# Half projections of q ahead of the output projection of their step, with VectorE's add behind the second maximum

## The chip, the cores and the metric

The kernel runs on the 8 NeuronCores of one Trainium2 chip, one image of the batch on each core, with the same program and no exchange between cores. The metric is the device time of the slowest core, in microseconds (us), lower is better.

## What is computed

Two attention layers, one after the other, on x of shape (8, 512, 32, 32): 8 images, 512 channels, 1024 pixels. The reference, cut to what matters:

```python
# layer 0
xn = group_norm(x2, gn_w, gn_b)                      # 32 groups
qkv = einsum('oc,bct->bot', qkv_w, xn) + qkv_b
q, k, v = split into 8 heads of 64 channels
weight = softmax(einsum('bct,bcs->bts', q * scale, k * scale))
h = einsum('oc,bct->bot', proj_w, a) + proj_b        # a = weight applied to v
x = (x2 + h) / sqrt(2)
# layer 1: the same without the norm, and out = attention(x) + x
```

All in float32. The kernel keeps the precision of the projections by splitting x and the weights into a rounded part (HI) and the rest (LO), and sums three products.

## The kernel before

Each engine has its own instruction list, written out by hand in one block of `build`; the engines meet at semaphores. There is no scheduler: the order in the code is the order in which each engine works.

A layer is 32 *steps*. A step is one pair of heads (of four pairs, p) and one block of 128 queries (of eight), with two *units*, one for each head: u = 2 * step and 2 * step + 1. For a unit TensorE makes the scores (128 x 1024, line 344) in one of three PSUM slots, VectorE their row maximum (line 571), ScalarE the exponential with its row sum (line 454), VectorE the reciprocal of that sum (line 576), GpSimd the scaling (line 750), and VectorE a transpose in squares of 32 (line 587). After every fourth unit, a *quarter*, SyncE issues 16 DMAs (line 265) that put the squares into their places for the attention product.

On TensorE *block s* means what the loop at line 426 does for step s: the scores of step s + 1, and then the items that `schedule` has put into `steps[layer][s]`. An item is one of

- `("q" or "k", pair, half)`: a half projection, twelve matmuls of 512 columns (line 312). ScalarE empties it (line 462) into the q or k of the pair;
- `("v", two, n)`: part of the projection of v (line 326), emptied by ScalarE (line 470);
- `("pv", p, quarter)`: the attention product of a quarter (line 375), emptied by ScalarE (lines 479, 480);
- `("proj", p, quarter, part)`: the output projection of a quarter, half of the channels, six matmuls of 256 columns (line 390). VectorE adds it to the result in SBUF (line 597).

All items share two small PSUM banks, `ps_small0` and `ps_small1`, which `group_banks` deals out alternately in the order of the items. TensorE waits for a bank to be emptied before it fills it again (`start_small`, line 281).

The first scores of a pair need all of k and the first half of q; its fifth need the second half of q. Scores of step s + 1 are in block s, so q(2,0) is wanted by block 15, q(2,1) by block 19, q(3,0) by block 23. `scores` waits for them through `emptied` (line 288): only where the item is still the last one in its bank.

On the other engines step s works on what block s - 1 left: VectorE and ScalarE in step s + 1 look at the items of block s under the name `before`. ScalarE takes the first input item between the two exponentials, the others behind the second. VectorE's step is, in lines 710 to 723:

```python
maxima(layer, 2 * step)
inverse(layer, 2 * step - 1); turn(layer, 2 * step - 2)
for key in projections: add_projection(layer, key)
maxima(layer, 2 * step + 1)
inverse(layer, 2 * step); turn(layer, 2 * step - 1)
```

Of the kernel before, what the change touches and what calls it, by code (L numbers as in the profile page):

```python
# [33 lines left out]
def schedule(layer):  # L34

    items = [[] for _ in range(STEPS)]
    for p in range(PAIRS):
        for quarter in range(4):
            step = 8 * p + 2 * quarter + 5
            for part in range(2):  # L40
                if step + 2 + part < STEPS - 1:
                    items[step + 2 + part].append(("proj", p, quarter, part))
    for step, item in ((0, ("v", 0, 1)), (1, ("v", 0, 2)), (1, ("v", 0, 3)), (2, ("k", 1, 0)),
# [3 lines left out]
        items[step].append(item)  # L47
    for p in range(PAIRS):
        for quarter in range(4):
            step = 8 * p + 2 * quarter + 5  # L50
            if step < STEPS - 1:
                items[step].append(("pv", p, quarter))
    return items
# [18 lines left out]
def group_banks():  # L72

    order = [(0, ("norm", "mean")), (0, ("norm", "var")), (0, FIRST_K), (0, FIRST_Q), (0, SECOND_K)]
    for layer in range(LAYERS):
        order += [(layer, key) for key in BETWEEN]
        order += [(layer, key) for step in schedule(layer) for key in step]
        order += [(layer, key) for key in END_A + END_B + END_C]
        if layer + 1 < LAYERS:
            order += [(layer + 1, FIRST_K), (layer + 1, FIRST_Q), (layer + 1, SECOND_K)]  # L80
    return {key: n % 2 for n, key in enumerate(found for found in order if found[1][0] != "turn")}


def build(nc, x, w, b, gn, pb, y):
# [9 lines left out]
    with ExitStack() as ctx:  # L94
# [78 lines left out]

        bank = group_banks()
        steps = [schedule(layer) for layer in range(LAYERS)]
        KINDS = "qkvo"
        halves = [slice(0, HALF), slice(HALF, T)]
# [58 lines left out]
        def quarter_cols(quarter):  # L236

            return slice(quarter * 256, (quarter + 1) * 256)
# [39 lines left out]
        def _(pe):  # L278
# [36 lines left out]
            def project_v(layer, key):  # L315

                _, two, n = key
                if n == 0:

                    pe.wait_ge(w_ready["v"], 2).then_inc(w_ready["v"], -2)  # L320
                out = start_small(layer, key)
                terms = [(wl, xl, k) for k in K_ORDER for wl, xl in ((HI, HI), (LO, HI), (HI, LO))]
                for i in range(2):
                    pixels = slice((2 * n + i) * P, (2 * n + i + 1) * P)
                    for m, (wl, xl, k) in enumerate(terms):
                        last = nc.tensor.matmul(out[:, i * 256:(i + 1) * 256], xs[:, xl, k, pixels], wv[:, wl, k, :], start=m == 0, stop=m == len(terms) - 1)  # L326
                last.then_inc(to_act, 1)
# [234 lines left out]
        def _(dve):  # L562
            def own(instruction):

                instruction.then_inc(dve_own, 1)
                dve.wait_ge(dve_own, 1).then_inc(dve_own, -1)

            def maxima(layer, u):

                dve.wait_ge(scores_ready, 1).then_inc(scores_ready, -1)  # L570
                nc.vector.tensor_reduce(neg_max[:, u % 2:u % 2 + 1], ps_s[(2 * layer * STEPS + u) % SLOTS][:], AX_X, ALU.max, negate=True).then_inc(max_ready, 1)  # L571

            def inverse(layer, u):

                dve.wait_ge(exp_done, 2 * layer * STEPS + u + 1)
                nc.vector.reciprocal(row_inv[:, u % 8:u % 8 + 1], row_sum[:, u % 2:u % 2 + 1]).then_inc(inv_ready, 1)  # L576

            def turn(layer, u):

                if u >= 4 * SHUFFLED:  # L580
                    return
                g = layer * QUARTERS + u // 4
                if u % 4 == 0 and g > 2:

                    dve.wait_ge(landed[(g - 3) % 2], landings(g - 3))
                dve.wait_ge(probs_ready, 2 * layer * STEPS + u + 1)
                done = nc.vector.transpose(blocks[g % 3][:, :, :, u % 2, u // 2 % 2, :].rearrange("p t c i -> p c t i"), probs_of(layer, u).rearrange("p (c t i) -> p c t i", t=4, i=QUAD))  # L587
                if u % 4 == 3:
                    done.then_inc(blocks_ready, 1)

            def add_projection(layer, key):

                _, p, quarter, part = key
                n = bank[layer, key]
                dve.wait_ge(to_dve, 1).then_inc(to_dve, -1)  # L595
                at = acc[:, 2 * part:2 * part + 2, quarter_cols(quarter)]
                add = nc.vector.tensor_tensor(at, ps_m[n][:].rearrange("p (c q) -> p c q", c=2), at, ALU.add)  # L597
                if p == PAIRS - 1 and quarter in ((1, 2, 3) if layer + 1 == LAYERS else (1, 2)):
                    own(add)
                    dve.sem_inc(small_free[n], 1)  # L600
                    dve.sem_inc(acc_done, 2)
                else:
                    add.then_inc(small_free[n], 1)
# [6 lines left out]
            def take(layer, key):  # L610
                if key[0] == "proj":
                    add_projection(layer, key)
                elif key[0] == "turn":
                    keep_turned(layer, key[1])
# [57 lines left out]
            def split_hi(half, c):  # L672

                dve.wait_ge(x_ready[late(c)], 1).then_inc(x_ready[late(c)], -1)
                nc.vector.tensor_copy(xs[:, HI, c, halves[half]], acc[:, c, halves[half]]).then_inc(x_hi, 1)

            def rest_x(layer, half, c, source):

                dve.wait_ge(x_hi, hi_count(layer, half, c))
                nc.vector.tensor_tensor(xs[:, LO, c, halves[half]], source[:, c, halves[half]], xs[:, HI, c, halves[half]].bitcast(F32), ALU.subtract).then_inc(x_split[half][1], 1)  # L680
# [28 lines left out]
            for layer in range(LAYERS):  # L709
                before = []  # L710
                for step in range(STEPS):
                    projections = [key for key in before if key[0] == "proj"]
                    maxima(layer, 2 * step)
                    if step:
                        inverse(layer, 2 * step - 1)
                        turn(layer, 2 * step - 2)
                    for key in projections:
                        add_projection(layer, key)
                    maxima(layer, 2 * step + 1)
                    inverse(layer, 2 * step)  # L720
                    if step:
                        turn(layer, 2 * step - 1)
                    before = steps[layer][step]
                inverse(layer, 2 * STEPS - 1)
                for key in before + END_A:
                    take(layer, key)
                if layer + 1 < LAYERS:
                    for c in range(KC):
                        split_hi(0, c)
                    for c in range(KC // 2, KC):  # L730
                        rest_x(layer + 1, 0, c, acc)
                for key in END_C:
                    take(layer, key)
                if layer + 1 < LAYERS:
                    for c in range(KC):
                        split_hi(1, c)
                    for c in range(KC // 2, KC):
                        rest_x(layer + 1, 1, c, acc)
# [116 lines left out]
```

## Time and profile before

| | us |
|---|---|
| median of 3 runs | 495.32 |
| lowest, highest | 494.28, 495.69 |
| the profiled execution | 495.4 |
| span of its slowest core (7), first to last instruction | 493.7 |
| spans of the 8 cores | 487.8 to 493.7 |
| TensorE busy, core 7 | 450.3 (91%) |
| VectorE | 372.1 (75%) |
| ScalarE | 252.4 (51%) |
| GpSimd | 220.9 (45%) |

The busy time of an engine is the union of its instructions; waiting isn't in it. In the rows below PE is TensorE, PEld its weight loads, DVE VectorE, ACT ScalarE, POOL GpSimd, SP SyncE; a q behind the name (ACTq) is the engine's instruction sequencer. L344 is line 344 of the kernel. A timeline row has its start, its duration, the operation, and in brackets how long the engine sat idle before it and what ended that. Rows of the timeline that merge several instructions show their count; matmul ends are modelled, and the last matmul of one group overlaps the first of the next by a little.

### The profile page before, as it was taken

To read this page: it belongs to the slowest core of one execution; us is meant where nothing else is said; L and a number is where in the kernel's file an instruction comes from. 1 tells how busy PE (TensorE), PEld (TensorE's weight loads), DVE (VectorE), ACT (ScalarE), POOL (GpSimd) and SP (SyncE) were. 2 spreads that over 40 slices of the span, in tenths; PEclk is the share of its full clock that TensorE was granted. 3 is DMA by queue.
4 is the path that set the end of the run, shared out by engine and by line. 5 is a ranking of instruction groups with operands and counts; after the bars stand their busy time and mean duration, and the time that the engine had idled before them with its cause. 6 is when DMAs were issued, how large, how long until landed. Compare 5 with 4: busy or idle time off the path is not lost. (4 is left out here: it accounts for less than half of the span.)

```text
span 493.7 us, 8504 instructions; the slowest of 8 cores (487.8 to 493.7 us)
## 1 busy us (share of the span) xinstructions
PE 450.3 (91%) x2756; PEld 293.5 (59%) x2756; DVE 372.1 (75%) x496; ACT 252.4 (51%) x437; POOL 220.9 (45%) x211
## 2 busy tenths in 40 slices
PE   0389999999999999988999999999999999988995
PEld 0257767666565565544876766666656566544584
DVE  4675776888888885888765577688888888788842
ACT  1535565555545554544543556555544555354464
POOL 1542454545544552654332445554554554345321
PEclk9999999999999999988999999999999999998899
DMA  8400588997978897888700058779787777477763
GB/s 187 112 1 1 118 192 169 207 211 167 206 176 186 168 212 160 198 182 196 161 2 1 22 145 202 178 177 224 186 201 172 171 185 176 115 176 168 177 172 106
DMA packets 32171, 76.08 MB, mean 154 GB/s; under 512 B 10112, under 2 KB 11136, under 8 KB 32128
## 3 DMA queue, kind: packets, MB, share of 16 engines
q1 hardware_dynamic: 28384, 68.73, 59.1%
q10 hardware_dynamic: 3744, 6.82, 7.6%
q8 instruction: 22, 0.36, 0.3%
q14 instruction: 21, 0.17, 0.1%
HBM read 10.51 MB, written 2.10 MB: 26 GB/s over the span
## 5 line engine op out<-in xcount | busy, mean ns | idle before, releaser
L750 POOL TENSOR_SCALAR probs<-probs,row_inv 128x1024 f32<-128x1024 f32 x120 | 134.7, 1123 | 210.0 <-POOLq L749 108.8
L571 DVE TENSOR_REDUCE neg_max<-ps_scores 128x1 f32<-128x1024 f32 x128 | 155.2, 1213 | 85.1 <-DVEq L570 84.6
L454 ACT ACTIVATE probs<-ps_scores,neg_max 128x1024 f32<-128x1024 f32 x120 | 134.3, 1119 | 137.6 <-ACTq L450 137.1
L587 DVE STREAM_TRANSPOSE probs_blocks<-probs 128x1024 f32<-128x1024 f32 x120 | 146.8, 1223 | 0.0
L344 PE MATMUL ps_scores<-k_heads,q_heads 64*128 64x512 f32 x512 | 132.0, 635 | 14.4 <-ACT probs L454 7.4
L375 PE MATMUL ps_small<-probs_t,v_pixels 128*64 128x256 f32 x1024 | 117.4, 383 | 0.8 <-PEq L284 0.8
L375 PEld LDWEIGHTS ps_small<-probs_t,v_pixels 128*64 128x64 f32 x1024 | 72.8, 137 | 36.1 <-issue 1.6
L344 PEld LDWEIGHTS ps_scores<-k_heads,q_heads 64*128 64x128 f32 x512 | 45.2, 189 | 66.1 <-issue 47.3
L390 PEld LDWEIGHTS ps_small<-o_hi,w_o 128*128 128x128 f32 x256 | 44.6, 193 | 41.9 <-issue 41.9
L390 PE MATMUL ps_small<-o_hi,w_o 128*128 128x256 f32 x256 | 62.9, 310 | 1.2 <-PEq L284 1.1
L312 PE MATMUL ps_small<-xs,w_k 128*128 128x512 f32 x192 | 50.0, 409 | 7.1 <-DVE xs L669 6.0
L597 DVE TENSOR_TENSOR acc<-ps_small,acc 128x512 f32<-128x512 f32 x64 | 42.4, 663 | 12.9 <-DVEq L595 12.7
L326 PEld LDWEIGHTS ps_small<-w_v,xs 128*128 128x128 f32 x384 | 47.0, 191 | 6.2 <-issue 6.1
L326 PE MATMUL ps_small<-w_v,xs 128*128 128x256 f32 x384 | 49.0, 285 | 0.0
L312 PEld LDWEIGHTS ps_small<-xs,w_k 128*128 128x128 f32 x192 | 36.2, 195 | 19.0 <-DVE xs L669 7.4
L312 PE MATMUL ps_small<-xs,w_q 128*128 128x512 f32 x192 | 46.8, 393 | 0.0
L312 PEld LDWEIGHTS ps_small<-xs,w_q 128*128 128x128 f32 x192 | 35.3, 188 | 10.0 <-issue 3.0
L390 PE MATMUL ps_small<-o_lo,w_o 128*128 128x256 f32 x128 | 36.6, 286 | 0.0
L766 POOL TENSOR_TENSOR o_lo<-o_sum,o_hi 128x256 fp32r<-128x256 f32 x32 | 24.0, 749 | 15.2 <-POOLq L765 15.2
L390 PEld LDWEIGHTS ps_small<-o_lo,w_o 128*128 128x128 f32 x128 | 24.9, 195 | 0.0
L454 ACT ACTIVATION_READ_ACCUMULATOR probs<-ps_scores,neg_max 128x1 f32 x120 | 23.3, 194 | 0.0
L576 DVE RECIPROCAL row_inv<-row_sum 128x1 f32<-128x1 f32 x128 | 19.0, 148 | 3.0 <-ACT probs_blocks L454 2.6
(64 smaller groups left out, 236.7 us busy)
## 6 DMA issues: line engine op xcount, KB each, us to landing
probs_t<-probs_blocks SPq DMA_DIRECT2D x480, 128.0 KB, 3.0
w_stage<-w ACTq DMA_DIRECT2D x26, 256.0 KB, 5.0
acc<-x SPq DMA_DIRECT2D x8, 256.0 KB, 6.1
probs_t<-w SPq DMA_DIRECT2D x4, 256.0 KB, 9.0
y<-acc SPq DMA_DIRECT2D x4, 256.0 KB, 2.1
y<-acc SPq DMA_DIRECT2D x8, 128.0 KB, 1.9
w_stage<-w SPq DMA_DIRECT2D x2, 256.0 KB, 5.6
bias<-b SPq DMA_DIRECT2D x1, 12.0 KB, 8.5
```

Source lines behind the costliest of these rows:

```text
L312: last = nc.tensor.matmul(out[:], wt[kind][:, wl, k, :], xs[:, xl, k, halves[half]], start=n == 0, stop=n == len(terms) - 1)
L326: last = nc.tensor.matmul(out[:, i * 256:(i + 1) * 256], xs[:, xl, k, pixels], wv[:, wl, k, :], start=m == 0, stop=m == len(terms) - 1)
L344: last = nc.tensor.matmul(ps_s[(first + h) % SLOTS][:, halves[half]], qs[rows, p % 2, qb * P:(qb + 1) * P], ks[rows, p % 2, halves[half]], ...
L375: last = nc.tensor.matmul(out[h * D:(h + 1) * D, 0:256], vst[:, p, c, h * D:(h + 1) * D], pt[quarter % 2][:, :, c, h, :].rearrange("p a (b ...
L390: last = nc.tensor.matmul(out[:, i * 256:(i + 1) * 256], wo[p % 2][:, wl, 2 * part + i, :], o[:, quarter % 2, :], start=n == 0, stop=n == 2)
L454: nc.scalar.activation(probs_of(layer, u), ps_s[n % SLOTS][:], ACT.Exp, bias=neg_max[:, u % 2:u % 2 + 1], accum_out=row_sum[:, u % 2:u % 2 ...
L571: nc.vector.tensor_reduce(neg_max[:, u % 2:u % 2 + 1], ps_s[(2 * layer * STEPS + u) % SLOTS][:], AX_X, ALU.max, negate=True).then_inc(max_ ...
L576: nc.vector.reciprocal(row_inv[:, u % 8:u % 8 + 1], row_sum[:, u % 2:u % 2 + 1]).then_inc(inv_ready, 1)
L587: done = nc.vector.transpose(blocks[g % 3][:, :, :, u % 2, u // 2 % 2, :].rearrange("p t c i -> p c t i"), probs_of(layer, u).rearrange("p ...
L597: add = nc.vector.tensor_tensor(at, ps_m[n][:].rearrange("p (c q) -> p c q", c=2), at, ALU.add)
L750: nc.gpsimd.tensor_scalar(probs_of(layer, u), probs_of(layer, u), row_inv[:, u % 8:u % 8 + 1], 1.0, ALU.mult, ALU.mult).then_inc(probs_rea ...
L766: nc.gpsimd.tensor_tensor(o_lo[:, quarter % 2, :], o_sum[:, quarter % 2, :], o_hi[:, quarter % 2, :].bitcast(F32), ALU.subtract).then_inc( ...
```

## The change

Three halves of q, q(2,0), q(2,1) and q(3,0), go to the head of their block, ahead of its output projection. k(3,1) goes from block 22 to block 20. In the steps whose items begin with such a q, VectorE does the add behind the second maximum and its reciprocal. As banks are dealt out in order, the q items and the projections beside them swap banks. One line is added near the top, so lines of the changed kernel stand one higher, and six higher behind the loop of VectorE.

```diff
@@ -43,8 +43,9 @@
     for step, item in ((0, ("v", 0, 1)), (1, ("v", 0, 2)), (1, ("v", 0, 3)), (2, ("k", 1, 0)),
                        (3, ("k", 1, 1)), (3, ("q", 1, 0)), (4, ("q", 1, 1)), (5, ("v", 1, 0)), (6, ("v", 1, 1)), (8, ("v", 1, 2)),
                        (10, ("k", 2, 0)), (12, ("k", 2, 1)), (14, ("q", 2, 0)), (16, ("v", 1, 3)), (18, ("q", 2, 1)),
-                       (20, ("k", 3, 0)), (22, ("k", 3, 1)), (22, ("q", 3, 0)), (24, ("q", 3, 1))):
-        items[step].append(item)
+                       (20, ("k", 3, 0)), (20, ("k", 3, 1)), (22, ("q", 3, 0)), (24, ("q", 3, 1))):
+
+        items[step].insert(0 if item in (("q", 2, 0), ("q", 2, 1), ("q", 3, 0)) else len(items[step]), item)
     for p in range(PAIRS):
@@ -710,14 +711,19 @@
                     projections = [key for key in before if key[0] == "proj"]
+                    behind_q = bool(projections) and before[0][0] == "q"
                     maxima(layer, 2 * step)
                     if step:
                         inverse(layer, 2 * step - 1)
                         turn(layer, 2 * step - 2)
-                    for key in projections:
-                        add_projection(layer, key)
+                    if not behind_q:
+                        for key in projections:
+                            add_projection(layer, key)
                     maxima(layer, 2 * step + 1)
                     inverse(layer, 2 * step)
+                    if behind_q:
+                        for key in projections:
+                            add_projection(layer, key)
                     if step:
                         turn(layer, 2 * step - 1)
```

TensorE, first layer, block 14 and the scores of block 15. Before, the projection (into bank 1) and then q (into bank 0):

```order
L390 MATMUL ps_small1<-o_hi,w_o0 128x256
L390 MATMUL ps_small1<-o_lo,w_o0 128x256
L390 MATMUL ps_small1<-o_hi,w_o0 128x256 x2
L390 MATMUL ps_small1<-o_lo,w_o0 128x256
L390 MATMUL ps_small1<-o_hi,w_o0 128x256
L312 MATMUL ps_small0<-xs,w_q 128x512 x12
L344 MATMUL ps_scores2<-k_heads,q_heads 128x512
```

The same place after the change:

```order
L313 MATMUL ps_small1<-xs,w_q 128x512 x12
L391 MATMUL ps_small0<-o_hi,w_o0 128x256
L391 MATMUL ps_small0<-o_lo,w_o0 128x256
L391 MATMUL ps_small0<-o_hi,w_o0 128x256 x2
L391 MATMUL ps_small0<-o_lo,w_o0 128x256
L391 MATMUL ps_small0<-o_hi,w_o0 128x256
L345 MATMUL ps_scores2<-k_heads,q_heads 128x512
```

q now stands in bank 1 and six matmuls of the projection, in bank 0, stand between it and the scores. Blocks 18 and 22 look the same.

TensorE, first layer, block 20 and the scores of block 21, before:

```order
L390 MATMUL ps_small<-o_lo,w_o 128x256
L390 MATMUL ps_small<-o_hi,w_o 128x256
L312 MATMUL ps_small<-xs,w_k 128x512 x12
L344 MATMUL ps_scores<-k_heads,q_heads 128x512 x4
L390 MATMUL ps_small<-o_hi,w_o 128x256
```

The same place after the change:

```order
L391 MATMUL ps_small<-o_lo,w_o 128x256
L391 MATMUL ps_small<-o_hi,w_o 128x256
L313 MATMUL ps_small<-xs,w_k 128x512 x24
L345 MATMUL ps_scores<-k_heads,q_heads 128x512 x4
L391 MATMUL ps_small<-o_hi,w_o 128x256
```

Both halves of k now stand in one block (24 matmuls); block 22 has twelve fewer.

VectorE, first layer, step 15, from its first maximum on. Before:

```order
L571 TENSOR_REDUCE neg_max<-ps_scores 128x1
L576 RECIPROCAL row_inv<-row_sum 128x1
L587 STREAM_TRANSPOSE probs_blocks<-probs 128x8x4x32
L597 TENSOR_TENSOR acc<-ps_small,acc 128x2x256
L571 TENSOR_REDUCE neg_max<-ps_scores 128x1
L576 RECIPROCAL row_inv<-row_sum 128x1
L587 STREAM_TRANSPOSE probs_blocks<-probs 128x8x4x32
```

The same place after the change:

```order
L572 TENSOR_REDUCE neg_max<-ps_scores 128x1
L577 RECIPROCAL row_inv<-row_sum 128x1
L588 STREAM_TRANSPOSE probs_blocks<-probs 128x8x4x32
L572 TENSOR_REDUCE neg_max<-ps_scores 128x1
L577 RECIPROCAL row_inv<-row_sum 128x1
L598 TENSOR_TENSOR acc<-ps_small,acc 128x2x256
L588 STREAM_TRANSPOSE probs_blocks<-probs 128x8x4x32
```

The add has gone behind the second maximum and its reciprocal, and stands ahead of the second transpose only.

## Rows read from the trace of the kernel before

**Rows 1.** Cores: span, mean granted TensorE clock; slowest and fastest

```profile
core 5: 487.8 us, clock 1.000
...
core 7: 493.7 us, clock 0.984
```

**Rows 2.** Waits of TensorE: total us, times, longest us

```profile
PE ps_scores L344 <- ACT probs L454: 7.4, 4, 1.9
...
PE ps_scores L344 <- ACT q_heads L462: 3.5, 4, 0.9
PE ps_scores L344 <- issue: 1.8, 2, 0.9
```

**Rows 3.** Timeline of TensorE, block 14: start, us, instruction, [idle before <- what ended it]

```profile
129.07 1.99 PE L344 MATMUL ps_scores<-k_heads,q_heads 64*128 64x512 f32 x8
130.99 0.39 PE L390 MATMUL ps_small<-o_hi,w_o 128*128 128x256 f32 x1
...
131.81 2.91 PE L312 MATMUL ps_small<-xs,w_q 128*128 128x512 f32 x12
135.58 1.99 PE L344 MATMUL ps_scores<-k_heads,q_heads 64*128 64x512 f32 x8 [0.86 <-ACT q_heads L462]
```

**Rows 4.** Timeline of ScalarE, the same block

```profile
133.57 0.19 ACT L454 ACTIVATION_READ_ACCUMULATOR probs<-ps_scores,neg_max 128x1 f32 x1
134.84 0.69 ACT L462 ACTIVATE q_heads<-ps_small,bias 128x512 f32<-128x512 f32 x1 [1.08 <-ACTq L461]
```

**Rows 5.** Timeline of TensorE, core 7, first layer, blocks 20 to 22

```profile
167.06 1.99 PE L344 MATMUL ps_scores<-k_heads,q_heads 64*128 64x512 f32 x8
...
172.64 1.99 PE L344 MATMUL ps_scores<-k_heads,q_heads 64*128 64x512 f32 x8
...
179.06 1.99 PE L344 MATMUL ps_scores<-k_heads,q_heads 64*128 64x512 f32 x8
...
181.80 2.91 PE L312 MATMUL ps_small<-xs,w_k 128*128 128x512 f32 x12
184.55 2.88 PE L312 MATMUL ps_small<-xs,w_q 128*128 128x512 f32 x12
188.34 1.99 PE L344 MATMUL ps_scores<-k_heads,q_heads 64*128 64x512 f32 x8 [0.91 <-issue]
```

**Rows 6.** Timeline of TensorE, first layer, block 4

```profile
70.05 3.01 PE L312 MATMUL ps_small<-xs,w_q 128*128 128x512 f32 x12
72.99 1.99 PE L344 MATMUL ps_scores<-k_heads,q_heads 64*128 64x512 f32 x8
```

**Rows 7.** Timeline of VectorE, core 7, step 15 and the maximum after it

```profile
131.20 1.23 DVE L571 TENSOR_REDUCE neg_max<-ps_scores 128x1 f32<-128x1024 f32 x1 [1.07 <-DVEq L570]
...
133.56 0.65 DVE L597 TENSOR_TENSOR acc<-ps_small,acc 128x512 f32<-128x512 f32 x1
134.14 1.21 DVE L571 TENSOR_REDUCE neg_max<-ps_scores 128x1 f32<-128x1024 f32 x1
...
135.33 1.22 DVE L587 STREAM_TRANSPOSE probs_blocks<-probs 128x1024 f32<-128x1024 f32 x1
137.71 1.23 DVE L571 TENSOR_REDUCE neg_max<-ps_scores 128x1 f32<-128x1024 f32 x1 [1.16 <-DVEq L570]
```

**Rows 8.** Timeline of VectorE, core 7, step 22, the add

```profile
183.56 0.65 DVE L597 TENSOR_TENSOR acc<-ps_small,acc 128x512 f32<-128x512 f32 x1
```

**Rows 9.** Windows, core 7: stretch, us, busy of PE, PEld, DVE, ACT, POOL, PEclk, DMA

```profile
129.07:135.58 6.51, 5.64 (x28) 3.58 (x27) 5.44 (x8) 3.86 (x8) 2.95 (x3) 1.00 0.88 190
210.00:245.00 35.00, 31.63 (x207) 19.84 (x208) 27.89 (x41) 17.31 (x31) 16.31 (x16) 0.90 0.83 189
```

**Rows 10.** Timeline of TensorE, core 5, attention of pair 3, quarter 1

```profile
232.43 3.67 PE L375 MATMUL ps_small<-probs_t,v_pixels 128*64 128x256 f32 x32 [0.31 <-issue]
```

**Rows 11.** The DMA queue's issues of line 265, core 7, two quarters

```profile
L265 SPq DMA_DIRECT2D probs_t<-probs_blocks x16: 507/577/1143, 180.2 to 190.8; - x16
...
L265 SPq DMA_DIRECT2D probs_t<-probs_blocks x16: 507/580/1021, 195.9 to 205.2; - x16
```

## The prediction

> **What bounds the kernel now.** I read the cores first. The slowest core takes 493.7 us at a mean granted clock of 0.984, the fastest 487.8 us at 1.000 [rows 1]: the same program, 5.9 us apart. The reader is to see that part of the measured time is TensorE's clock, which the diff doesn't touch directly. The page gives TensorE 450.3 us busy, 91% of the span, VectorE 75%. TensorE works through its list nearly without a hole, so only what closes a hole, or opens one, can move the time. The view of waits lists the holes inside the heads' loop: four on the eviction of q (3.5 us together), two more of 0.9 us called "issue" (1.8 us), and four on an exponential (7.4 us together) [rows 2]. The diff aims at the first six: 5.3 us, 1.1% of the time.
>
> The timeline shows what the first of them is. In block 14 TensorE does scores, an output projection, a half projection of q, and then the next scores, which stand 0.86 us behind the end of q's matmuls [rows 3]. ScalarE starts to empty that q 0.12 us after its last matmul, takes 0.69 us, and TensorE starts 0.05 us later [rows 3, 4]. Nothing else lies between. The two "issue" holes are the same thing at block 22, whose last item is also a half of q: 0.91 us [rows 5].
>
> **The change, part by part.** No instruction is added or removed; every DMA, eviction and add is still there. Three things move in each layer.
>
> *q in front of the output projection, blocks 14 and 18.* The projection now covers q's eviction. Before, scores to scores took 135.58 - 129.07 = 6.51 us [rows 3]. Now the path is: scores, 130.99 - 129.07 = 1.92 us [rows 3]; q right behind scores, 3.01 us to its last end, from a half of q that already stands so in block 4 [rows 6]; then the same 0.86 us from the last matmul over the eviction to the next scores. Sum 5.79 us, a gain of 0.72. The other side is TensorE's own work: scores, projection and twelve matmuls without a wait take 172.64 - 167.06 = 5.58 us in block 20 [rows 5]. So the projection [rows 3] (131.81 - 130.99 = 0.82 us alone) covers the eviction all but about 0.2 us, and a hole of that size stays. Ends: 0.93 us if nothing stays; nothing at all if ScalarE comes late. I take 0.72, as its terms are all rows of the same work. ScalarE is in time: the exponential in front of the eviction ends at 133.57 + 0.19 = 133.76, q's matmuls then at 130.99 + 3.01 = 134.00 [rows 3, 4, 6], a margin of 0.24 us.
>
> *k(3,1) from block 22 to block 20, and q(3,0) to the head of block 22.* k(3,1) costs 184.55 - 181.80 = 2.75 us behind another half [rows 5], the same work in either block. Before, blocks 20 and 22 took 5.58 + (188.34 - 179.06) = 14.86 us [rows 5]; now 5.58 + 2.75 + 5.79 = 14.12, a gain of 0.74. k(3,1) takes the bank of its block's projection, so it waits for VectorE's add. In block 22 of before q(3,0) did just that: the add ran from 183.56 for 0.65 us, to 184.21, and q started at 184.55 with no hole [rows 5, 8]. Margin 0.3 us, cost nothing; if the cover were gone, some tenths in each layer. Neither half of k is needed before the scores of block 23.
>
> *VectorE's add behind the second maximum.* The projection now ends last in its block, near 134.7 on the clock of [rows 3]. Left in its old place, where the add started at 133.56 [rows 7], the add would hold up the second maximum by over 1 us. Instead the maximum starts at 133.56, it and the reciprocal take 135.33 - 134.14 = 1.19 us, to 134.75, and the add starts then or a tenth later. Queued behind the add are one transpose and the next step's first maximum. Add 0.58 (134.14 - 133.56) and transpose 1.2 us end near 136.6. That maximum came 137.71 - 135.58 = 2.13 us after its scores started [rows 3, 7], so is due at 134.86 + 2.13 = 137.0: 0.4 us to spare. The bank that the add frees is wanted by the attention matmuls of the next block, 1.92 + 0.82 = 2.74 us after scores start, at 137.6, and is free at 135.5: 2.1 us to spare. Bank 1, which q now holds, is freed by ScalarE before the scores even start, so the next block's projection doesn't wait. I cost this part at nothing, hidden by VectorE's idle 1.16 us before that maximum [rows 7].
>
> *Clock.* Across the block with the 0.86 us hole core 7's granted clock is 1.00, the full 2.4 GHz; from 210 to 245 us, where the exponential holes of up to 1.9 us lie, it is 0.90 [rows 2, 9]. So the six holes cost their length and no clock, and I add nothing. The Trainium skill, page "TensorE: Matmul & The Clock Gate", section "A second HAM failure mode: psum-queue depth-cycling", says otherwise of such code: groups that cycle through PSUM banks idle so often in small bits that the clock swings between its levels. By that each of the six would also carry a half-clock stretch, about 1.5 us by the core difference below, and the time would come out near 482 us; the row speaks against it.
>
> *Sum.* 2 x (2 x 0.72 + 0.74) = 4.4 us. The profiled execution took 495.4 us (span 493.7 and 1.7 around it): 495.4 - 4.4 = **491.0 us**. The median of the runs shown, 495.32, is 0.1 below it, which changes nothing. What is late next at the six places is still q's eviction, by some 0.2 us, and after that TensorE itself.
>
> **The rivals.**
> *The clock moves too.* Core 7 loses 5.9 us to core 5, and 0.90 over 35 us is 7 us at half clock; a mean of 0.984 over the span is some 16 us at half clock in all, so four or so stretches, about 1.5 us each. They follow the four exponential waits, which stay [rows 1, 2, 9]. But other cores have the same waits and keep 1.000, so it is a matter of when a wait falls. The change brings the second layer's waits 2.2 us nearer to the first's, and the slowest core may no longer catch all four: with two fewer, 491.0 - 2.9 = 488.1 us. The Trainium skill (same page, section "What's actually happening") has the clock monitor run free of the kernel's start, which fits cores that differ. One more instead would give 492.5.
> *Half the gain.* If ScalarE's exponential ends after q's matmuls, or k(3,1) waits for its add, each place gives back some tenths: half of 4.4 is 493.2 us. For it: margins of 0.24 and 0.3 us. Against: both come from rows of the same sequence.
> *No change: the transposed blocks' DMA is the bound.* On core 5 the attention of pair 3, quarter 1, which comes right after the loop, waits 0.31 us with no engine as releaser [rows 10], as for a landing. If the queue of 16 transfers a quarter set the pace, all that TensorE gains would be waited for there: 495.4 us. Against it: 16 issues take 190.8 - 180.2 = 10.6 us, and the next 16 start at 195.9 [rows 11], 15.7 us after the first. The moved k(3,1) and the saved wait narrow exactly this spacing, to 15.7 - 2.75 - 0.74 = 12.2 us, still above 10.6.
> *Slower: VectorE becomes the bound.* The add stands at the head of an in-order engine and waits for a projection that ends last. If it slips by more than its 0.4 us, the next maximum slips, and from some 2 us on so do its exponential and the scores behind that, a hole like the present ones on an exponential, 1.85 us each (7.4 / 4) [rows 2]. At all six places: 495.4 - 4.4 + 6 x 1.85 = 502.1 us. Against: 0.4 us of slack, and the 2 us beyond it.
> *The edit doesn't do what it says:* the scores could wait for more than q. Against it: the order of the program has q, projection, scores in this row, and the wait in front of scores asks for q's bank alone. I give it no chance.
>
> **How the numbers follow.** Forecast 0.64; clock better 0.18; half the gain 0.09; no change 0.05; slower 0.04. The first three are faster by over 0.3% (1.5 us, below 493.8), about what a measurement of this kernel can tell from no change, but for 0.01 of the third, which falls within it with the fourth: faster 0.90, same 0.06, slower 0.04. The range takes in the gain's ends (5.6 us: 489.8), the clock case down to two stretches fewer, and upwards one stretch more: 488.0 to 492.8 us.
>
> **What would show it.** Right: the six waits on q or "issue" fall from 0.87 or 0.91 to about 0.2 us; the blocks with q(2,0), q(2,1) and q(3,0) take 5.8 us from scores to scores; block 20 takes 8.3; the add runs after the second maximum with the next maximum's idle time near 0.4; the four exponential waits stay 1.85; cores at clock 1.000 come out near 483.5 us. Wrong: a wait of TensorE on an add or an exponential in blocks 15 to 23, a longer wait before that attention of pair 3, quarter 1, or the cores at full clock not faster by some 4 us.

## The result, and the profile after

The changed kernel takes 489.31 us in the median of 4 runs (488.93 to 490.48), beside 495.50 us for the kernel before on the same chip (494.28 to 497.31). The ratio is 0.9875, with a 95% interval of 0.9848 to 0.9902: 6.2 us faster, clear of noise. The forecast was 491.0 us, range 488.0 to 492.8, so the measured time lies inside, 1.7 us below the forecast. In single executions the cores of one die run at a clearly lower clock and take longer; they are left out of the medians and ratios below, except where the first group is said to have nothing else.

Cores of the changed kernel, against [rows 1]; core 1 is the slowest and core 7 the fastest:

```profile
core 1: 487.8 us, clock 0.990
...
core 7: 484.5 us, clock 0.996
```

The slowest core has come down from 493.7 to 487.8 us, by 5.9. The fastest has come down by 3.3 only, from 487.8 to 484.5, and its mean clock is no longer 1.000. The cores lie closer together, 3.3 us instead of 5.9. That is the first sign that two things have happened: the order of work gives the same to every core, and the clock has changed from core to core.

Waits of TensorE, core 1, as in [rows 2]: in total, times, longest.

```profile
PE ps_scores L345 <- ACT probs L455: 7.4, 4, 1.8
...
PE ps_small L376 <- issue: 1.1, 1, 1.1
PE ps_scores L345 <- ACT q_heads L463: 0.9, 6, 0.2
```

The six waits on an eviction of q, 3.5 + 1.8 = 5.3 us before, are now 0.9 us. The four waits on an exponential are as long as they were, 7.4 us. New in the list is 1.1 us in front of an attention product (line 376). It is that of pair 3, quarter 1, in the first layer:

```profile
231.57 3.67 PE L376 MATMUL ps_small<-probs_t,v_pixels 128*64 128x256 f32 x32 [1.12 <-issue]
```

In [rows 10] this wait was 0.31 us. A longer one there was among the prediction's signs of being wrong, so it comes back below.

Timeline of TensorE, core 1, block 14 and the scores behind it, against [rows 3]:

```profile
129.72 1.99 PE L345 MATMUL ps_scores<-k_heads,q_heads 64*128 64x512 f32 x8
131.63 3.01 PE L313 MATMUL ps_small<-xs,w_q 128*128 128x512 f32 x12
134.49 0.28 PE L391 MATMUL ps_small<-o_hi,w_o 128*128 128x256 f32 x1
...
135.51 1.99 PE L345 MATMUL ps_scores<-k_heads,q_heads 64*128 64x512 f32 x8 [0.15 <-ACT q_heads L463]
```

The reader is to see the order turned round, q at 131.63 and the projection at 134.49, and the wait shrunk from 0.86 to 0.15 us. Scores to scores is 135.51 - 129.72 = 5.79 us, before 6.51. Blocks 20 to 22, against [rows 5]:

```profile
166.28 1.99 PE L345 MATMUL ps_scores<-k_heads,q_heads 64*128 64x512 f32 x8
...
169.02 5.63 PE L313 MATMUL ps_small<-xs,w_k 128*128 128x512 f32 x24
174.58 1.99 PE L345 MATMUL ps_scores<-k_heads,q_heads 64*128 64x512 f32 x8
...
181.00 1.99 PE L345 MATMUL ps_scores<-k_heads,q_heads 64*128 64x512 f32 x8
182.92 3.01 PE L313 MATMUL ps_small<-xs,w_q 128*128 128x512 f32 x12
...
186.81 1.99 PE L345 MATMUL ps_scores<-k_heads,q_heads 64*128 64x512 f32 x8 [0.16 <-ACT q_heads L463]
```

Block 20, now with both halves of k (24 matmuls in one row, no gap between the halves), takes 174.58 - 166.28 = 8.30 us, block 22 186.81 - 181.00 = 5.81. Together 14.11, before 14.86.

VectorE and then ScalarE in the same step 15, against [rows 7] and [rows 4]:

```profile
133.06 1.23 DVE L588 STREAM_TRANSPOSE probs_blocks<-probs 128x1024 f32<-128x1024 f32 x1
134.21 1.18 DVE L572 TENSOR_REDUCE neg_max<-ps_scores 128x1 f32<-128x1024 f32 x1
...
135.51 0.69 DVE L598 TENSOR_TENSOR acc<-ps_small,acc 128x512 f32<-128x512 f32 x1
136.12 1.24 DVE L588 STREAM_TRANSPOSE probs_blocks<-probs 128x1024 f32<-128x1024 f32 x1
137.64 1.23 DVE L572 TENSOR_REDUCE neg_max<-ps_scores 128x1 f32<-128x1024 f32 x1 [0.29 <-DVEq L571]
```

```profile
134.21 0.19 ACT L455 ACTIVATION_READ_ACCUMULATOR probs<-ps_scores,neg_max 128x1 f32 x1
134.77 0.69 ACT L463 ACTIVATE q_heads<-ps_small,bias 128x512 f32<-128x512 f32 x1 [0.37 <-ACTq L462]
```

The second maximum starts straight behind the first transpose. The add follows at 135.51, and the next maximum, at 137.64, still has 0.29 us of idle time in front of it. ScalarE waited 0.37 us for q, so it was there first.

To read the gain without the clock, I take a stretch that is all at full clock: from the first scores of the second layer to the first wait on an exponential. Core 7 of the kernel before, then core 1 of the changed one:

```profile
266.75 1.99 PE L344 MATMUL ps_scores<-k_heads,q_heads 64*128 64x512 f32 x8 [0.87 <-ACT k_heads L462]
```

```profile
263.10 1.99 PE L345 MATMUL ps_scores<-k_heads,q_heads 64*128 64x512 f32 x8 [0.86 <-ACT k_heads L463]
```

The stretch ends at 443.20 and at 437.34 (the rows stand below, with the clock). 443.20 - 266.75 = 176.45 and 437.34 - 263.10 = 174.24: 2.21 us a layer, 4.4 in both. So of 6.2 us, 4.4 are the order of work. What is left comes mostly from the last part of each layer, behind the four waits on an exponential. In the second layer:

```profile
443.20 3.43 PE L344 MATMUL ps_scores<-k_heads,q_heads 64*128 64x512 f32 x8 [1.84 <-ACT probs L454]
...
456.01 2.59 PE L344 MATMUL ps_scores<-k_heads,q_heads 64*128 64x512 f32 x8 [1.84 <-ACT probs L454]
```

```profile
437.34 3.56 PE L345 MATMUL ps_scores<-k_heads,q_heads 64*128 64x512 f32 x8 [1.84 <-ACT probs L455]
...
450.15 2.73 PE L345 MATMUL ps_scores<-k_heads,q_heads 64*128 64x512 f32 x8 [1.84 <-ACT probs L455]
```

The same eight matmuls take 1.99 us at full clock. Behind these waits they take up to 3.43 or 3.56, as TensorE runs at its lower level (1.2 GHz) there. A window of core 1 of the changed kernel shows it. The clock is the figure ahead of the last two:

```profile
438.00:440.00 2.00, 2.00 (x8) 0.69 (x4) 2.00 (x3) 1.00 (x1) 0.89 (x2) 0.50 0.91 209
```

The slowest core of before had four such stretches, two in each layer; the slowest one of the changed kernel has the two shown, and none in its first layer. From these scores to the next ones the stretch adds 1.53 to 1.67 us to the 6.43 us that it takes at full clock, on every core of the two kernels that has one.

The 5.9 us between the two slowest cores can then be added up. The order gives 4.4. Two stretches fewer, those of the first layer, give 1.67 + 1.60 = 3.27. Against that stand the 1.12 us in front of the attention product, which core 7 of before did not have, and a loop that begins 0.63 us later (its first scores start at 35.72 us, before at 35.09): 4.4 + 3.27 - 1.12 - 0.63 = 5.9.

### The profile page after: what moved, and what is told of

It reads as the page before. It is cut to its first block and busy times, and to the rows that moved or that the text cites. A ratio compares the mean times of both kernels' runs of the same rounds, so it can differ in the third digit from the quotient of the medians.

```text
span 487.8 us, 8504 instructions; the slowest of 8 cores (484.5 to 487.8 us)
## 1 busy us (share of the span) xinstructions
PE 447.2 (92%) x2756; PEld 293.3 (60%) x2756; DVE 372.5 (76%) x496; ACT 252.5 (52%) x437; POOL 221.1 (45%) x211
## 5 line engine op out<-in xcount | busy, mean ns | idle before, releaser
L345 PE MATMUL ps_scores<-k_heads,q_heads 64*128 64x512 f32 x512 | 129.5, 625 | 10.0 <-ACT probs L455 7.4
L391 PE MATMUL ps_small<-o_hi,w_o 128*128 128x256 f32 x256 | 61.6, 305 | 1.1 <-PEq L285 1.1
L480 ACT ACTIVATE o_hi<-ps_small,bias 128x256 fp32r<-128x256 f32 x32 | 15.0, 468 | 12.3 <-ACTq L478 12.3
```

The costliest lines, as they stand in the source:

```text
L345: last = nc.tensor.matmul(ps_s[(first + h) % SLOTS][:, halves[half]], qs[rows, p % 2, qb * P:(qb + 1) * P], ks[rows, p % 2, halves[half]], ...
L391: last = nc.tensor.matmul(out[:, i * 256:(i + 1) * 256], wo[p % 2][:, wl, 2 * part + i, :], o[:, quarter % 2, :], start=n == 0, stop=n == 2)
L480: nc.scalar.activation(o_hi[:, quarter % 2, :], ps_m[n][:, 0:256], ACT.Identity, bias=bias_at(layer, p, 2))
```

## The experiments

Each kernel ran beside the kernel before on the same chip, so times are compared within a group. The chip of the first group had its clock lowered, on one die for long parts of the run (mean granted clock of its cores mostly 0.96 to 0.99, the kernel before 502.06 us). For three of its four kernels, all but a_k31_only, there is no undisturbed ratio, and what is said of them rests on cores of the other die (4 to 7).

**a_after_again**: the changed kernel as it is.

> The changed kernel itself, beside which the others of this group are read. Theory (each of the six waits for q's eviction shrinks from 0.87 or 0.91 us to 0.15, which is 4.4 us, and the rest of the gain is half-clock stretches that the slowest core happens to miss): 488.9 to 490.5 us again, ratio to before 0.987, the cores with few stretches near 484.5 us. Rival (all of the gain lies in the order of work, the clock plays no part): the same time, but cores within 1 us of each other and no relation of span and mean clock.

499.59 us beside 502.06, on the lowered clock. The six waits are 0.15 us again. From this run I use core 4, whose clock was full up to the waits on exponentials.

**a_add_old**: VectorE's add back in its old place, the moved items kept.

```diff
-                    behind_q = bool(projections) and before[0][0] == "q"
+                    behind_q = False
```

> The changed kernel with VectorE's add back in front of the second maximum. Theory (VectorE has slack, the late add is harmless and isn't needed either): VectorE waits some 1.1 us with nothing to do ahead of the add at the six places, the next maximum starts 0.7 us late, and the scores behind it have 1.9 us of slack, so TensorE doesn't feel it: within 0.5 us of the changed kernel. Rival (the late add is what makes the moved q pay): each of the six places loses 0.5 to 1 us, 3 to 6 us in all, with new waits of the scores on an exponential in blocks 16, 20 and 24.

499.37 us beside 502.06, not to be told from a_after_again by the time on that chip. The traces tell them apart, and both theories fall. From the first scores to the first wait on an exponential core 4 takes 210.69 - 35.59 = 175.10 us; with the late add it takes 209.65 - 35.40 = 174.25. So the old place costs 0.85 us a layer, 0.27 to 0.31 at each of the six places (in the first layer 5.98, 8.61 and 5.85 us from scores to scores in blocks 16, 20 and 24, against 5.70, 8.30 and 5.57): not nothing, and not 0.5 to 1 us. In the eight executions of each kernel cores 4 to 7 took 489.4 us on average, against 486.9 with the late add. Nor is it a wait on an exponential. Timeline of TensorE, core 4, block 16, two steps behind the moved q:

```profile
141.81 1.99 PE L345 MATMUL ps_scores<-k_heads,q_heads 64*128 64x512 f32 x8
...
144.42 0.28 PE L391 MATMUL ps_small<-o_hi,w_o 128*128 128x256 f32 x1
144.76 3.10 PE L327 MATMUL ps_small<-w_v,xs 128*128 128x256 f32 x24
147.79 1.99 PE L345 MATMUL ps_scores<-k_heads,q_heads 64*128 64x512 f32 x8
```

and ScalarE in that time:

```profile
142.57 1.11 ACT L455 ACTIVATE probs<-ps_scores,neg_max 128x1024 f32<-128x1024 f32 x1 [1.71 <-ACTq L451]
...
143.67 0.47 ACT L480 ACTIVATE o_hi<-ps_small,bias 128x256 fp32r<-128x256 f32 x1
144.03 0.48 ACT L481 ACTIVATE o_sum<-ps_small,bias 128x256 f32<-128x256 f32 x1
```

The block takes 147.79 - 141.81 = 5.98 us, against 5.70 in a_after_again. Between the last matmul of the projection and the projection of v lie 0.34 us instead of some 0.12: v wants bank 0, and ScalarE empties the attention product out of it until 144.03 + 0.48 = 144.51. The early add holds up the second maximum, that the exponentials, and behind these stands the eviction. So the delay reaches TensorE by way of ScalarE and a bank. The late add is worth 1.7 us in both layers together; the chain is read at one place of one trace, the size at all six (the second: 439.44 - 364.12 = 75.32 against 437.49 - 363.02 = 74.47 from q(2,0) on).

**a_k31_only**: the kernel before, with k(3,1) alone in block 20.

```diff
-                       (20, ("k", 3, 0)), (22, ("k", 3, 1)), (22, ("q", 3, 0)), (24, ("q", 3, 1))):
+                       (20, ("k", 3, 0)), (20, ("k", 3, 1)), (22, ("q", 3, 0)), (24, ("q", 3, 1))):
```

> The kernel before with k(3,1) alone moved from block 22 to block 20. Theory: moved work costs the same there and q(3,0) still stands last in its block, so the wait of 0.87 us stays: 495.4 us, ratio 1.00 within 0.003, but for the clock. Rival (the double block 20 and the shorter block 22 change something by themselves, VectorE's add for k's bank or a tighter queue of DMAs): over 1 us off in either direction, with a wait in block 20 or at the attention of blocks 21 to 25.

502.53 us beside 502.21, ratio 0.9993 (0.9944 to 1.0041). Core 7, second layer, at full clock:

```profile
268.05 1.99 PE L344 MATMUL ps_scores<-k_heads,q_heads 64*128 64x512 f32 x8 [0.86 <-ACT k_heads L462]
```

```profile
444.42 2.46 PE L344 MATMUL ps_scores<-k_heads,q_heads 64*128 64x512 f32 x6 [1.84 <-ACT probs L454]
```

176.37 us, against 176.45: the move by itself changes nothing. It only makes room, so that q(3,0) can stand first in block 22.

**c_q2_only**: only q(2,0) and q(2,1) in front, block 22 as before.

```diff
-                       (20, ("k", 3, 0)), (20, ("k", 3, 1)), (22, ("q", 3, 0)), (24, ("q", 3, 1))):
+                       (20, ("k", 3, 0)), (22, ("k", 3, 1)), (22, ("q", 3, 0)), (24, ("q", 3, 1))):
-        items[step].insert(0 if item in (("q", 2, 0), ("q", 2, 1), ("q", 3, 0)) else len(items[step]), item)
+        items[step].insert(0 if item in (("q", 2, 0), ("q", 2, 1)) else len(items[step]), item)
```

> Only q(2,0) and q(2,1) in front of their projection (with VectorE's late add there); k(3,1) and q(3,0) stay in block 22 as before. Theory (each place pays for itself): four waits at 0.15 us, two still at 0.9, so the span of a core with the same clock lies 1.5 us above the changed kernel and 2.9 below the kernel before. Rival (the gain comes from the move of k(3,1), or needs all of it): as slow as the kernel before, or as fast as the changed one.

492.17 us beside 497.3, ratio 0.9898 (0.9882 to 0.9913). Core 0, second layer:

```profile
263.88 1.99 PE L345 MATMUL ps_scores<-k_heads,q_heads 64*128 64x512 f32 x8 [0.86 <-ACT k_heads L463]
```

```profile
438.88 2.61 PE L345 MATMUL ps_scores<-k_heads,q_heads 64*128 64x512 f32 x8 [1.84 <-ACT probs L455]
```

175.00 us: 1.45 below the kernel before, 0.76 above the changed one. Each place pays for itself, 0.73 us for each of the two and 0.76 for the third.

**a_fill** and **b_before_fill**: the clock by itself. In the changed kernel and in the kernel before, TensorE computes the output projections of blocks 26 and 28 three times into the same bank. The waits on an exponential are then filled with work whose result is thrown away, all but the last time's.

```diff
-                for i in range(2):
+                again = 3 if key in (("proj", 2, 1, 1), ("proj", 2, 2, 1)) else 1
+                for i in [half for _ in range(again) for half in range(2)]:
```

> The changed kernel, in which the output projections of blocks 26 and 28 are computed three times over into the same bank (the result is that of the last time), some 1.45 us more of matmuls each, inside TensorE's four waits of 1.85 us on an exponential. Theory (half-clock stretches follow those four waits): the waits shrink to 0.4 us, no stretch between 200 and 470 us on any core, all cores near 483.7 us, time 485.5 us: 4 us faster than the changed kernel although TensorE does more. Rival (the clock is no part of it, or falls for another reason): 489.3 us, or up to 5.8 us more if the repeats aren't hidden.

> The kernel before, with the output projections of blocks 26 and 28 computed three times over, as in a_fill. Theory (the slowest core of the kernel before lost up to 5.9 us to half-clock stretches behind its four exponential waits): 4 to 6 us faster than the kernel before without any change of its order, cores near 488 us on an undisturbed die. Rival (the stretches fall where they like): within 1 us of the kernel before.

The time of a_fill, 496.60 us beside 499.59 for a_after_again, is that of a lowered clock on both sides. On cores 4 to 7 its eight executions took 485.3 us on average, against 486.9, but the slowest of the four was no faster (488.0 and 488.2 in the median). b_before_fill took 493.83 us beside 496.56, ratio 0.9950 (0.9924 to 0.9975): 2.7 us faster with 24 matmuls more in each layer. As expected, the four waits shrink from 1.85 to 0.4 us, and on none of the sixteen cores of the two runs does a half-clock stretch follow one; between 205 and 230 us and between 432 and 455 us all of them have a granted clock of 1.00. In the kernel before, four of eight cores had at least one. Against expectation, the time fell by 2.7 us, not by 4 to 6. In the profiled execution two cores of b_before_fill, 4 and 5, are over 3 us slower than its other six. One of them, beside core 3:

```profile
core 3: 487.9 us, clock 1.000
...
core 5: 495.5 us, clock 0.993
```

```profile
229.56 1.99 PE L344 MATMUL ps_scores<-k_heads,q_heads 64*128 64x512 f32 x8
...
237.38 6.44 PE L375 MATMUL ps_small<-probs_t,v_pixels 128*64 128x256 f32 x32 [4.93 <-issue]
```

Core 3 shows what the order of before costs at full clock throughout, 487.9 us. Core 5 stands still for 4.93 us in front of the attention of pair 3, quarter 1, and then does it at half clock (6.44 us, where it takes 3.67). The DMAs that it waits for:

```profile
L265 SPq DMA_DIRECT2D probs_t<-probs_blocks x16: 508/575/1009, 220.1 to 229.7; - x16
...
DMA to landing us min/median/max: 4.3/6.3/7.6
```

The last is issued at 229.7 us, and they land up to 7.6 us after their issue. So the mechanism of the third rival of the prediction is there, if not for the change: where the landing of that quarter is late, it ends the wait. It is also what kept cores of a_fill slow: core 6 waited 2.13 us at the same place, with half clock behind it.

**c_after_load**: the changed kernel, with one load of 256 KB of weights for the next layer, which ScalarE issues in step 28 of the first layer while those 16 transfers run, put off to step 31.

```diff
-                        if at + 1 == step:
+                        if (31 if at == 27 else at + 1) == step:
                             next_stage(n)
```

> The changed kernel with one load of weights, which ScalarE issues in step 28 of the first layer (for the next layer's second q), put off to step 31. Theory (that load shares the DMA engines with the 16 transfers of quarter (3,1), which in the first layer land 2.4 to 7.6 us behind their last issue but in the second layer, where there is no load, always 2.4 us): they land 2.4 us behind in both layers, the wait of TensorE in front of that quarter's attention goes, 0 to 1 us faster. Rival (landing is late for another reason, the issues themselves or the other cores): first layer as before.

489.09 us, against 491.09 for the changed kernel in the same group (c_after): ratios to the kernel before 0.9845 (0.9827 to 0.9862) and 0.9881 (0.9857 to 0.9904). The last landing comes 2.4 to 3.7 us behind the last issue in the first layer, where c_after has 3.5 to 6.7, and 2.3 to 2.4 in the second in both. Five cores still have over 3 us, so the load is at most part of it. The expectation was that TensorE's wait would go, and it didn't: on six cores 0.2 to 1.0 us of it were left, where c_after has 0.4 to 0.8 on six. What is gone is the one wait of 3.9 us, on core 6 of c_after, and with one trace of each kernel that may be chance; the intervals of the two ratios overlap a little.

**c_after**: the changed kernel for that group. One of its cores (6) had such a late landing, a wait of 3.9 us for it and a half-clock stretch behind that, and was its slowest, 491.7 us where the others had 484.5 to 488.1. The kernel before took 497.3 us in this group.

> The changed kernel again, beside which the others of this group are read: ratio to the kernel before about 0.988, on a chip whose clock isn't lowered.

**b_first**: the same trick at the head of each layer. The half projection q(0,1) goes in front of the first scores, where it stands over the eviction of k(0,1).

```diff
+                run(layer, BETWEEN[0])
                 scores(layer, 0)
-                for key in BETWEEN:
+                for key in BETWEEN[1:]:
                     run(layer, key)
```

> The changed kernel, with the same trick at the head of each layer: the half projection q(0,1) in front of the layer's first scores, where it covers the eviction of k(0,1), for which TensorE waits 0.87 us in each layer. Theory (a projection in front of the scores hides the eviction, and TensorE sets the pace there): two waits of 0.87 us go, 1.7 us faster than the changed kernel. Rival (the first exponentials start 2 us later and the scores behind them wait for these instead): 0 to 2 us slower, with a wait of line 345 on an exponential in blocks 0 to 2.

489.83 us, against 490.62 for the changed kernel in the same group (**b_after**); ratios 0.9875 (0.9832 to 0.9917) and 0.9881 (0.9847 to 0.9915). The two waits of 0.87 us are gone and no wait on an exponential has come in blocks 0 to 2, but the times don't tell 1.7 us from none. On average over all cores it is 1.4 us faster (485.4 against 486.8 us). In the profiled execution its slowest cores (486.8 us) had three half-clock stretches each, those of b_after (486.9, 487.0) one and two.

> The changed kernel once more, as the one beside which the others of this group are read; the chip of the group before it had its clock lowered to 0.81 on whole dies for stretches. Both theories: as the chip's clock allows, 2 to 6 us faster than the kernel before.

**b_first_fill** and **c_best**: both edits together, and then with the load put off as well.

> The changed kernel with both: q(0,1) in front of the first scores and the repeated output projections in blocks 26 and 28. Theory (the two are independent): the gains add, 1.7 + 3 to 4 us faster than the changed kernel, undisturbed cores near 482 us. Rival (one needs what the other takes): no faster than the better of the two alone.

> The changed kernel with all three: q(0,1) in front of the first scores of a layer, the repeated output projections in blocks 26 and 28, and the weight load put off to step 31. Theory (half-clock stretches follow any wait of about 1.8 us or more; the last ones stood behind a late landing): no stretch between 200 and 470 us on any core, all cores near 482 us, 484 to 486 us in all, ratio 0.98 or below. Rival (the stretches come back elsewhere): 488 to 490 us.

b_first_fill: 488.56 us, ratio 0.9831 (0.9797 to 0.9864). Six of its cores took 481.8 to 484.1 us; the other two took 485.7 and 488.6, behind waits of 2.4 and 4.3 us for a landing as above. Expected were 4.7 us or more below the changed kernel; it was 2.1. c_best: 484.46 us beside 497.3, ratio **0.9752** (0.9733 to 0.9770). Its cores:

```profile
core 0: 482.7 us, clock 0.998
core 1: 481.2 us, clock 0.999
core 2: 482.4 us, clock 0.999
core 3: 482.2 us, clock 0.997
core 4: 482.9 us, clock 0.998
core 5: 481.3 us, clock 1.000
core 6: 481.4 us, clock 0.998
core 7: 481.9 us, clock 0.997
```

All eight lie within 1.7 us, and from 28 to 480 us each has a granted clock of 1.00. Waits for the landing are left, of at most 0.9 us. The expectation was 484 to 486 us. It is the fastest version here, and it beats both kernels.

## Why the prediction was right, and where it was off

*The holes.* Right in place, number and size. From 0.86 or 0.91 us to "about 0.2": 0.15 or 0.16 measured. Blocks 14 and 22 "5.8 us": 5.79 and 5.81. Block 20 "8.3": 8.30. The sum was 2.18 us a layer, measured 2.21. c_q2_only and a_k31_only split it as the parts were costed: 0.73, 0.73, 0.76, and nothing for k(3,1). The numbers came out because every term was the same work in another order, read from rows at the same clock.

*ScalarE's margin.* Forecast 0.24 us ahead of the end of q's matmuls. With the 0.12 us from there to the start of the eviction that is 0.36, and ScalarE's own wait for q was 0.37 us.

*VectorE.* The change as made costs nothing, as forecast; of the 0.4 us to spare 0.29 were left. But the prediction gave the wrong account of what the late add saves. It spoke of holding up the second maximum and followed VectorE's own list only. a_add_old showed the price, some 0.28 us a place, and that it is paid on ScalarE: the eviction of the attention product comes late, and its bank with it. That is two engines and a bank away from the add.

*The clock.* This is the term that was off. The likeliest case had the half-clock stretches of the slowest core stay as they were, and the time lies 1.7 us below it. The first rival had two stretches fewer, at 0.18, and 488.1 us. In the profiled run two fewer is what happened, and they gave back 3.3 us where 2.9 were counted. The slowest core's loss shrank by 1.5 us only, as the wait for the landing took 1.1 of it and the later start 0.6. That the range held the time is owed to its reach down to that case. The case itself was given one chance in five or six, and the prediction had no means of telling which core would be hit.

That the clock moved wasn't the luck of one run. In groups b and c the ratio is 0.9881 both times, 5.9 and 6.2 us, and on average over all cores the gain is 5.0 us in both, a little more than the 4.4 of the order. But it moved both ways. Before, the slowest core had four stretches behind the waits and others none; after, each core of the profiled run has at least one. In the 24 executions of the changed kernel no core has a mean clock above 0.996, while in most of those of the kernel before one had 0.998 or more. So there is no core at full clock to hold against the forecast of 483.5 us; core 7 of a_fill comes nearest, 483.6 us at 0.998. Why the new order shares the stretches out more evenly was not shown.

That the stretches follow the four waits was an inference ahead of the runs. b_before_fill, a_fill, b_first_fill and c_best show it: shorten the waits to 0.4 us and no stretch follows any of them, on any of the 32 cores in the four kernels that were filled.

The Trainium skill, "TensorE: Matmul & The Clock Gate", section "A second HAM failure mode: psum-queue depth-cycling", would have had the short waits cost clock as well. At the six places of the change the traces disagree: the scores behind each of them took 1.99 us on all eight cores of the kernel before. At the head of the first layer they come nearer to it. Two short waits stand close together there, and on core 4 of the kernel before half clock follows them:

```profile
33.72 0.47 PE L312 MATMUL ps_small<-xs,w_k 128*128 128x512 f32 x1 [0.98 <-PEq L308]
35.05 3.36 PE L344 MATMUL ps_scores<-k_heads,q_heads 64*128 64x512 f32 x8 [0.86 <-ACT k_heads L462]
```

Over all traces such a stretch shows at these scores on 22 of the 88 cores whose kernel has the wait of 0.86 us, and on none of the 24 in b_first, b_first_fill and c_best, where q(0,1) has taken its place.

*The landing.* The rival of no change was refused for the right reason: 16 issues still fit into the spacing of the quarters. But the 0.31 us of [rows 10] was the tip of something larger, which the sum had at nothing. It was 1.1 us on the slowest core of the changed kernel and up to 4.9 us in b_before_fill, each time in the first layer. What makes it so long isn't settled. In c_after_load and c_best, with the load of weights put off, no wait there exceeds 1.0 us, against up to 3.9 and 4.3 in c_after and b_first_fill; yet in c_after_load landings of over 3 us behind the last issue remained, and waits of the usual length with them. No run varied the other cores' traffic.

## What to carry to other kernels

When an engine waits at a hand-over for another to empty what it has just made, look for work in the same block that can stand between, and cost it as the same rows in another order. Then ask who stands behind whatever you moved, through the other engines and the banks, as that is where the late price is paid. And where a program's time is that of the slowest of eight cores, compare cores of equal clock before explaining a difference. Filling TensorE's long waits with repeated matmuls gave 2.7 us here, over half of what the reordering gave by itself, and then the next wait showed, on a DMA.

## What the runs showed of the hardware

Whether a wait of 1.85 us costs clock differed from core to core in the same run: of the four waits in the kernel before none, one, three or four. One stretch costs 1.5 to 1.7 us from scores to scores, also where the scores themselves show less (3.04 us where 1.99 us is usual, with 1.60 lost), as the rest of it falls on the matmuls behind them. A third value of the granted clock, 0.81, showed on whole dies of the first group's chip, and with it the kernel before took 502 us instead of 495.5. Eight matmuls of the scores take 2.39 us there, where 1.99 is usual. Windows of core 0 in a_after_again; the clock is again the figure ahead of the last two:

```profile
298.00:312.00 14.00, 14.00 (x72) 8.81 (x72) 9.51 (x12) 7.61 (x13) 7.11 (x7) 0.81 0.82 188
```

The cores of the other die show 1.00 in the same 14 us. And the same 16 transfers landed 2.3 to 2.4 us behind their last issue in every second layer, and up to 7.6 us behind it in first layers.
